# Four layer norms of a token tower: the apply step moves from VectorE to ScalarE

**Profile.** One profiled execution on the slowest core, in us unless ns is written; L12 is line 12 of the kernel. 1 busy time (PEld: TensorE's weight loads), 2 busy tenths in 40 slices (PEclk: granted clock), 3 DMA queues, 4 the chain that ended last, 5 costly groups with the idle time before them and its releaser, 6 DMA issues.

```text
span 1657.9 us, 20001 instructions
## 1 busy us (share of the span) xinstructions
PE 1252.8 (76%) x7510; PEld 858.7 (52%) x7510; DVE 1054.9 (64%) x2119; ACT 559.0 (34%) x767; POOL 227.8 (14%) x308
## 2 busy tenths in 40 slices
PE   3655246559976898769975997599768986699678
PEld 2333124356645575636653764466455755466546
DVE  4678745685577756684677467856676576847423
ACT  3665321334224432423152314242334224232231
POOL 9000102110211020022001111102110201100000
PEclk8777557769997899779986998699879997799779
DMA  8996000000000000000000000000000000000000
GB/s 303 369 380 215 1 0 11 1 0 1 11 10 1 1 12 11 0 1 11 1 11 1 1 11 11 0 1 11 11 1 0 11 11 0 1 1 1 10 1 10
DMA packets 20573, 59.78 MB, mean 36 GB/s; under 512 B 4859, under 2 KB 13988, under 8 KB 16900
## 3 DMA queue, kind: packets, MB, share of 16 engines
q1 hardware_dynamic: 15892, 52.14, 8.7%
q0 software_dynamic: 4592, 6.46, 1.4%
HBM read 55.44 MB, written 3.15 MB: 35 GB/s over the span
## 4 chain that ended last, share of the span: by engine, by line
PE 56%; DVE 23%; issue 8%; DMA 6%; ACT 4%; SPq 1%; POOL 1%; DVEq 0%; ACTq 0%; PEldq 0%; POOLq 0%
PE ps L1047 20%; PE ps L1053 7%; DMA xh<-in_wcat 6%; PE ps L1242 5%; PE ps L1206 5%; PE ps L1132 3%; PE ps L1218 3%; PE ps L1190 3%; DVE ws L797 2%; PE ps L1093 2%; DVE stab L920 2%; PE ps L1055 1%; DVE xh L749 1%; ACT xh L481 1%; DVE big_b L820 1%
## 5 line engine op out<-in xcount | busy, mean ns | idle before, releaser
L1047 PE MATMUL ps<-xh,wcat 128*128 128x512 f16 x1560 | 380.1, 397 | 48.5 <-DVE xh L749 45.5
L1047 PEld LDWEIGHTS ps<-xh,wcat 128*128 128x128 f16 x1560 | 153.5, 101 | 238.6 <-DVE xh L749 51.9
L1093 PE MATMUL ps<-ident,norm 128*64 128x128 f32 (+1 forms) x384 | 69.4, 339 | 168.9 <-DVE norm L701 93.9
L392 POOL TENSOR_TENSOR rstd<-rstd,half 128x4 f32<-128x4 f32 x64 | 69.5, 1085 | 818.0 <-DVE rstd L697 815.1
L582 ACT ACTIVATE big_a<-ps 128x512 f32<-128x512 f32 x96 | 57.3, 597 | 340.8 <-PE ps L1047 340.7
L1053 PE MATMUL ps<-wcat,xh 128*128 128x384 f16 (+3 forms) x1120 | 151.1, 273 | 12.3 <-DVE xh L749 9.0
L1093 PEld LDWEIGHTS ps<-ident,norm 128*64 128x64 f32 (+1 forms) x384 | 51.8, 155 | 183.5 <-DVE norm L701 99.6
L1242 PE MATMUL ps<-down,big_b 128*128 128x192 f32 x768 | 134.9, 328 | 6.6 <-DVE big_b L1012 6.6
L1012 DVE TENSOR_TENSOR big_b<-ps,big_a 128x512 f32<-128x512 f32 x96 | 66.4, 692 | 105.2 <-PE ps L1047 99.1
L1242 PEld LDWEIGHTS ps<-down,big_b 128*128 128x128 f32 x768 | 125.2, 190 | 15.0 <-DVE big_b L1012 10.5
L480 ACT ACTIVATE ps<-ps,ln_cols 128x512 f32<-128x512 f32 (+1 forms) x48 | 35.6, 742 | 286.8 <-PE ps L1093 286.8
(11 more groups left out here) (227 smaller groups left out, 2080.2 us busy)
## 6 DMA issues: line engine op xcount, KB each, us to landing
big_a<-in_embeddings SPq DMA_DIRECT2D x14, 1344.0 KB, 14.3
big_b<-in_embeddings SPq DMA_DIRECT2D x14, 1344.0 KB, 14.1
norm<-in_wcat SPq DMA_DIRECT2D x7, 494.5 KB, 10.2
xh<-in_wcat SPq DMA_DIRECT2D x14, 247.2 KB, 12.7
out<-tok SPq DMA_DIRECT2D x8, 384.0 KB
big_a<-in_lora_a SPq DMA_DIRECT2D x14, 112.0 KB, 15.3
big_b<-in_lora_a SPq DMA_DIRECT2D x14, 112.0 KB, 15.3
down<-in_down POOLq DMA_DIRECT2D x1, 1152.0 KB, 19.4
```

The source lines that it names most:

```text
L392: nc.gpsimd.tensor_tensor(rstd[s][:, i_out, :], in0, half[:], ALU.pow).then_inc(*q)
L1047: last = nc.tensor.matmul(dst, w, xh[s][0:rows, plane, t0:t1], start=(n == 0), stop=(n == len(terms) - 1))
L1093: last = nc.tensor.transpose(bank[0:chans.stop - chans.start, src[part], t * P:(t + 1) * P], NX[s][:, t, chans], ident[:])
```

**Timings so far.**

- time, median of 3 runs: 1663.85 us (1662.52 to 1665.6)
- the profiled execution's own time: 1659.67 us
- its span: 1657.9 us
- mean granted TensorE clock: 0.841 of full
- TensorE matmul / VectorE / ScalarE / GpSimd busy: 1252.8 / 1054.9 / 559.0 / 227.8 us
- chain of waits that ended last: PE 56%, DVE 23%, issue 8%, DMA 6%, ACT 4%

**Reference program.**

```python
def _ln(x, w, b):
    mu = x.mean(-1, keepdims=True)
    var = ((x - mu) ** 2).mean(-1, keepdims=True)
    return (x - mu) / jnp.sqrt(var + EPS) * w + b

x = x + sr * y @ Wo_a.T                                          # end of layer 0's attention
h = _ln(x, ln2_w, ln2_b)                                         # norm 1
kf = jnp.square(jax.nn.relu(h @ Wk_f.T))
x = x + jax.nn.sigmoid(h @ Wr_f.T) * (kf @ Wv_f.T)
...
h = h + _L0_ffn_ref(_layernorm(h, axis=-1), ...)                 # norm 2, before 8 experts
...
x = x + attn
h2 = _layernorm(x, ln2_g, ln2_b)                                 # norm 4
h2 = jax.nn.gelu(h2 @ W1 + b1, approximate=False) @ W2 + b2
...
h = h + _L1_ffn_ref(_layernorm(h, axis=-1), ...)                 # norm 5, before 1 + 3 experts
```

**Change tried.** The four single norms are applied by ScalarE as `Identity(x * scale + bias)` with scale = rstd and bias = -mean * rstd for each token (partition). VectorE makes -mean ahead of var + eps, GpSimd multiplies it with rstd after the power, ScalarE waits for that and writes the four tiles in its slot "norm", ahead of the evacuation of the transposes, and TensorE waits for ScalarE. The slots keep their order.

```diff
-        ln_dve, ln_pool = Steps("ln_dve", 4 * 4), Steps("ln_pool", 4)
+        ln_dve, ln_pool, ln_act = Steps("ln_dve", 4 * 3), Steps("ln_pool", 4 * 2), Steps("ln_act", 4)
...
+        NORM_ONCE = {1: 0, 2: 1, 4: 2, 5: 3}
...
             def ln_once(i, s, it):
-                pool.wait_ge(*ln_dve(s, it, 4 * i + 3))
+                pool.wait_ge(*ln_dve(s, it, 3 * i + 3))
                 power(s, 0, rstd[s][:, 3, :], ln_pool.step(s))
+                pool.wait_ge(*ln_pool(s, it, 2 * i + 1))
+                nc.gpsimd.tensor_tensor(rstd[s][:, 1, :], rstd[s][:, 1, :], rstd[s][:, 0, :], ALU.mult).then_inc(*ln_pool.step(s))
...
                 elif name == "norm":                      # ScalarE
+                    if k in NORM_ONCE:
+                        act.wait_ge(*ln_pool(s, it, 2 * NORM_ONCE[k] + 2))
+                        x = XA if k in (1, 4) else H
+                        for t in range(TILES):
+                            last = nc.scalar.activation(NX[s][:, t, :], x[s][:, t, :], ACT.Identity, bias=rstd[s][:, 1, t:t + 1], scale=rstd[s][:, 0, t:t + 1])
+                        last.then_inc(*ln_act.step(s))
...
                 dve.wait_ge(*f(s, it, k + 2))             # VectorE, end of ln_stats
+                if f is ln_dve:
+                    nc.vector.tensor_scalar(rstd[s][:, 1, :], mv[s][:, :, 0], -1.0, None, ALU.mult)
                 nc.vector.tensor_scalar(rstd[s][:, 3, :], mv[s][:, :, 1], LN_EPS, None, ALU.add).then_inc(*f.step(s))
-
-            def apply(dst, x, s):
-                for t in range(TILES):
-                    last = nc.vector.tensor_scalar(dst[s][:, t, :], x[s][:, t, :], mv[s][:, t, 0:1], rstd[s][:, 0, t:t + 1], ALU.subtract, ALU.mult)
-                return last
...
-                    else:                                 # VectorE, slot "norm"
-                        i = {1: 0, 2: 1, 4: 2, 5: 3}[k]
-                        dve.wait_ge(*ln_pool(s, it, i + 1))
-                        apply(NX, XA if k in (1, 4) else H, s).then_inc(*ln_dve.step(s))
...
-            NORMED = {0: (ln0_dve, 6), 1: (ln_dve, 4), 2: (ln_dve, 8), 3: (ln3_dve, 5), 4: (ln_dve, 12), 5: (ln_dve, 16)}
+            NORMED = {0: (ln0_dve, 6), 1: (ln_act, 1), 2: (ln_act, 2), 3: (ln3_dve, 5), 4: (ln_act, 3), 5: (ln_act, 4)}
```

More of the change, by code:

```diff
@@ L423, in stage @@
                     hold(idx_in[s], it + (UNIT + 1))
-                    hold(*ln_dve(s, it, 0))
+                    hold(*ln_act(s, it, 0))
                     hold(*hadd(s, it, 0))
@@ L459, in _ @@
         def _(act):
-            for f in (embed_act, ev, resid, kv_act, wkv_act, ff_act, moe_act, feat_act, stab_act, et_act, mlp_act, rt_act, ex_act):
+            for f in (embed_act, ev, resid, kv_act, wkv_act, ff_act, moe_act, feat_act, stab_act, et_act, mlp_act, rt_act, ex_act, ln_act):
                 f.credit(act)
@@ L845, in stage @@
                     if b:
-                        ln_stats(ln_dve, s, it, 4, H[s], TILES - 1)
+                        ln_stats(ln_dve, s, it, 3, H[s], TILES - 1)
                 elif (name, k) == ("route0", 0):
@@ L967, in stage @@
                     if b:
-                        ln_stats(ln_dve, s, it, 8, XA[s], TILES - 1)
+                        ln_stats(ln_dve, s, it, 6, XA[s], TILES - 1)
                 elif name == "mlp_out" and k % 2:
@@ L977, in stage @@
                     if b:
-                        ln_stats(ln_dve, s, it, 12, H[s], TILES - 1)
+                        ln_stats(ln_dve, s, it, 9, H[s], TILES - 1)
                 elif name == "route1":
```

**Estimate beforehand.** TensorE was taken to carry most of the chain, with each engine working in order. Seven full passes at +2.5 us (17.5) plus 2.4 for filling and draining took 1663.85 + 20 to 1684 us; expected 1683, between 1672 and 1692.

**Effect.** New time over old: 1.0187, so slower.

The changed kernel takes 1695.26 us (median of 4 runs, 1693.26 to 1699.28) against 1663.18 us before (4 runs, 1660.94 to 1665.6): ratio 1.0187, 95% interval 1.0165 to 1.0209 (the quotient of the two medians, 1.0193, lies within it). It is slower by 32 us, in the direction that was forecast, and 3 us beyond the upper end of the range.

The account below looks back on a forecast made before the run.

Parts of the forecast that it names:

- Norm 5, a stall of 3.2 us per pass: Norm 5's transposes: TensorE stands still 3.2 us while ScalarE finishes mix_k 2, then four tiles; no later gap returns it.
- Norm 1, 0.6 us lost: Norm 1: ScalarE's apply ends at 920.7, where TensorE came free at 920.18; 0.6 us lost per pass.
- Norm 4, 1.2 us won: Norm 4, between two wkv scans: ScalarE's apply frees VectorE; only 1.2 us won per pass, not the earlier transposes.
- Norm 2, at most 0.1 us won: Norm 2: the apply on the chain ends at 954.3, TensorE busy until about then; at most 0.1 us won.
- The sum of +2.5 us a pass: Whole pass: the four norms' terms, 3.2 + 0.6 - 1.2 - 0.1, give +2.5 us; 17.5 in seven full passes.
- The price of a stall as its own length: TensorE ahead of norm 5's transposes: standing still 3.2 us is charged as 3.2 us in the pass's sum.
- The filling and draining passes, 2.4 us for three norms that stand alone: Passes that fill and drain: three norms stand alone and lose some 0.7 to 0.9 us each, 2.4 together.
- The rival: VectorE as pacemaker: relief wins 1.2 us at norm 4, 1.3 at norm 2 per chunk; 1644 us; faster: 0.06.

**Why the prediction had the direction right and came out 12 us short.**

The main cause: ScalarE, which works strictly in order, reaches the apply of norm 5 (the norm ahead of layer 1's experts) only after the Relu and Square of mix_k 2 (a 128x512 product of layer 0's feed-forward, from the other stream). So TensorE, which carries the chain, waits 3.24 us ahead of norm 5's transposes in each of seven passes, and in three of them it then runs at half clock for part or all of the next 5 us. With norm 5's apply alone put back on VectorE the kernel took 1663.93 us (ratio to before 0.9989, 0.9974 to 1.0003); with norm 5's apply alone moved to ScalarE it took 1695.77 us (ratio 1.0191), the changed kernel's own time. With the same apply put ahead of mix_k 1 in ScalarE's order it took 1678.29 us, so the place in the order alone is worth 17 of the 32 us. The step from norm 5 to norm 2 (from GpSimd's power instruction for the one to that for the other) holds 30.7 of the 33.5 us between the two profiled spans.

Point by point:

- **Norm 5, a stall of 3.2 us per pass: right.** The prediction laid ScalarE's order against TensorE's: mix_k 2's Square ends, four tiles follow, TensorE waits meanwhile. The trace shows a wait of 3.24 us and a step 3.4 us longer (24.1 to 27.5 us). No later gap gave it back, as it said. That VectorE had "long" applied in the kernel before is too strong: its apply ended at 928.65 us, 0.7 us ahead of the transposes.
- **Norm 1, 0.6 us lost: right in kind.** The wait is 0.63 us in the trace of after, and the step that holds it grew by 0.75 us. The prediction's own two times, 920.7 and 920.18, give 0.5.
- **Norm 4, 1.2 us won: nearly right.** The step that holds it fell from 33.5 to 32.45 us in six of seven passes; the fourth rose from 35.6 to 37.3, at a lower clock. TensorE's transposes did come earlier, but the remainder on VectorE stayed behind its wkv work, so only VectorE's freed time counted.
- **Norm 2, at most 0.1 us won: a little low.** The steps that it lies in fell by 0.1 to 0.4 us.
- **The sum of +2.5 us a pass: right where the clock holds.** A whole pass took 177.4 us against 174.6, +2.8 us.
- **The price of a stall as its own length: this is the step that failed.** The sum charged 3.2 us for a wait of 3.2 us and put what TensorE's clock loses behind it at nothing, without a reason. In three of seven passes the granted clock behind the wait was 0.50 to 0.66 of full, 15 products took 5.02 instead of 3.40 us, and the step grew to 29.2 or 30.4 us. That is 6.2 us in the profiled run (199.3 us over seven steps against 193.1 with the wait filled). When TensorE was given 14 products to run through the wait, the clock stayed at full and the kernel took 1685.55 us (ratio 1.0114, 1.0086 to 1.0141, against 1.0187, 1.0165 to 1.0209, without them). That time is inside the stated range of 1672 to 1692 us and within 2 us of the sum of 1684, so the clock is most of what was missing. Behind the setup phase the two profiled runs differ by 11.0 us, and only 6.2 of them lie behind norm 5. A further 3.0 us lie in the fourth pass's step from norm 4 to norm 1 (37.3 against 34.3 us) and 2.2 in the stretch ahead of the last chunk's norm 4 (49.6 against 47.3 us), both at a lower clock; what lowered it there was not tested.
- **The filling and draining passes, 2.4 us for three norms that stand alone: too low.** Four stand alone (norms 1 and 2 of the first chunk, 4 and 5 of the last), and TensorE's wait ahead of each grew by 0.9 to 1.0 us, 3.8 in all. From the last pass's norm 5 to the end the profiled run lost 7.7 us: 3.8 in the seventh stall's step, 2.2 ahead of the last chunk's norm 4 (clock 0.71 against 0.79 before), and the rest behind it. With norm 5 alone on ScalarE that stretch was at its old length, so its loss doesn't follow from the wait at norm 5 alone.

The rival, by which VectorE sets the pace and its relief makes the kernel faster (1644 us), found no support: with the apply off VectorE at norms 1, 2 and 4 and norm 5's stall taken away, the kernel took 1663.93 us, the time of before.

On the clock, the Trainium skill, page "TensorE: Matmul & The Clock Gate", section "HAM oscillation — how this bites in real kernels", describes a matmul kernel whose waits for data let the clock fall, so that the next piece of work starts at the lower one. This case's trace agrees in kind, with a wait for ScalarE in place of a DMA: the granted clock was 0.66, 0.50 and 0.66 behind three of seven waits, and 1.00 behind the other four.

The apply on ScalarE brought no further load of ScalarE's function tables: both traces have 50 of them. The Trainium skill, page "ScalarE: Activation LUTs", section "Table sets: the hidden batching unit", says that identity is in every set, and the trace agrees.

**What to carry to other kernels.**

On engines that work in order, an operation moved to an idle-looking engine (ScalarE was busy 34% of the span) can cost less or more than its duration, by the place in the queue that it gets: lay the two engines' timelines side by side at each place where it lands, since four like moves here changed their steps by -1.1, -0.3, +0.75 and +3.4 us a pass (norms 4, 2, 1 and 5, where the clock held). If the engine that then waits is TensorE, at full clock and on the chain, add to the range what it loses at half clock behind the wait (1.7 to 2.9 us here, in three of seven passes). Keep the moves that don't make it wait, and for the one that does, look for a place further ahead in the other engine's order.

**What the runs showed of the hardware.**

- TensorE's clock falls behind waits of one and the same length in some passes and not in others: over the 5 us behind a wait of 3.23 us it was 0.66 in one pass and 1.00 in another. What decides between them was not tried.
- Much shorter waits can be followed by it too: with norm 5's apply ahead of mix_k 1, TensorE waited 0.94 and 0.48 us, ran at the full clock until 589.0 us, and had 0.58 over the 3 us from there in one pass, whose step took 27.5 us instead of 25.9. Small products of the router lay between, and what lowered the clock was not tested.
- More matmuls made the kernel faster: 112 products (14 in each of 8 chunks) whose results nobody reads, put where TensorE waits for norm 5, took the time from 1695.26 to 1685.55 us.
- Some instructions of VectorE and GpSimd take longer beside each other. At norm 4 in the kernel after, GpSimd's 128x768 product took 3.14 us, and VectorE's 128x774 product beside it 2.34 us where the one before it took 0.95. In the kernel before, GpSimd's product took 2.38 us there, and it was a VectorE scan beside it that took 3.13 us, where the same scan took 1.74 us later. For VectorE the price of 1.39 us was there before and only fell on another instruction. That the one engine slows the other was not tested by itself. The kernel after:

```profile
895.55 0.95 DVE L794 TENSOR_TENSOR ws<-ws 128x774 f32<-128x774 f32 x1
...
898.25 3.14 POOL L443 TENSOR_TENSOR big_a<-big_a,ws 128x768 f32<-128x768 f32 x1
...
899.88 2.34 DVE L794 TENSOR_TENSOR ws<-ws 128x774 f32<-128x774 f32 x1
```
